# One program block in place of four stages for an attention and expert kernel on eight cores

## The diff under test

All four stages become one block: the buffers are laid by hand into one area, some over others that are dead by then, and the semaphores count through. The router has fewer operations: both halves of the logits are added, and divided by the temperature, by one matmul with a small matrix (`halves`), ranks come from one subtraction and one comparison with a constant (1e-30 where the other expert is earlier, else 0), exp is 2/(1-t)-1 with t the tanh, and the second normalisation of the fallback goes. The first gates of an expert stage are issued as soon as the transposed rows are split, ahead of the logits; the rest of the router runs in the first two steps. The statistics of the router in attention a are taken tile by tile. Half of the pieces are split within the steps of experts 1, the low-rank products too. Attention b's first scores are issued ahead of the last two down products of experts 1, and its last value product and output within the first steps of experts 2. The matmuls on zeros at the three borders go.

```diff
@@ Router: logits back to rows, distances, ranks, weights
     def pe_logits_back(self):
-        pe, e = self.nc.tensor, 2 * EXPERTS
-        pe.wait_ge(self.lg_saved, 1)
+        pe, e = self.nc.tensor, EXPERTS
+        pe.wait_ge(self.lg_saved, self.base["lg_saved"] + 1)
         pe.sem_inc(self.keep["passed"], 1)
         for j in range(self.n):
-            ins = pe.transpose(self.banks[-1][:, j * e:(j + 1) * e], self.b["lg"][:, j * P:(j + 1) * P],
-                               self.keep["ident"][0:e, 0:e])
+            ins = pe.matmul(self.banks[1][:, j * e:(j + 1) * e], self.b["lg"][:, j * P:(j + 1) * P],
+                            self.keep["halves"][:], start=True, stop=True)
         ins.then_inc(self.lgT_ready, 1)
+    def act_tanh_logits(self):
+        act = self.nc.scalar
+        act.wait_ge(self.lgT_ready, self.base["lgT_ready"] + 1)
+        act.activation(self.part("th"), self.z(), ACT.Tanh, scale=0.5).then_inc(self.th_done, 1)
...
-    def dve_logits(self):
-        dve, v, e = self.nc.vector, self.part, EXPERTS
-        dve.wait_ge(self.lgT_ready, 1)
-        lgT = self.banks[-1][:, 0:self.n * 2 * e].rearrange("p (j e) -> p j e", e=2 * e)
-        dve.tensor_copy(v("lg2"), lgT).then_inc(self.lgT_saved, 1)
-        dve.wait_ge(self.lgT_saved, 1)
-        self.link(dve.tensor_tensor(v("z0"), v("lg2")[:, :, 0:e], v("lg2")[:, :, e:], ALU.add))
-        dve.tensor_scalar(v("z"), v("z0"), self.keep["inv_temp"][:, 0:1], None, ALU.mult).then_inc(self.z_done, 1)
...
     def dve_distance(self):
         dve, v = self.nc.vector, self.part
-        dve.wait_ge(self.th_done, 1)
-        self.link(dve.tensor_scalar(v("sig"), v("th"), 0.5, 0.5, ALU.mult, ALU.add))
-        self.link(dve.tensor_scalar(v("diff"), v("sig"), GOLD_C, None, ALU.subtract))
-        dve.scalar_tensor_tensor(v("dist"), v("diff"), -1.0, v("diff"), ALU.mult, ALU.max).then_inc(self.dist_done, 1)
-        self.link(dve.tensor_scalar(v("below"), v("z"), 0.0, None, ALU.is_le))
-        self.link(dve.scalar_tensor_tensor(v("zone"), v("z"), LOGIT_LO, v("below"), ALU.is_ge, ALU.mult))
+        dve.wait_ge(self.th_done, self.base["th_done"] + 1)
+        self.link(dve.tensor_scalar(v("off"), v("th"), 0.5, 0.5 - GOLD_C, ALU.mult, ALU.add))
+        dve.scalar_tensor_tensor(v("dist"), v("off"), -1.0, v("off"), ALU.mult, ALU.max).then_inc(self.dist_done, 1)
+        self.link(dve.tensor_scalar(v("below"), self.z(), 0.0, None, ALU.is_le))
+        ins = dve.scalar_tensor_tensor(v("zone"), self.z(), LOGIT_LO, v("below"), ALU.is_ge, ALU.mult)
+        ins.then_inc(self.lgT_read, 1)
...
-        self.link(dve.tensor_tensor(v("closer"), d_j, d_i, ALU.is_lt))
-        self.link(dve.tensor_tensor(v("tied"), d_j, d_i, ALU.is_equal))
-        self.link(dve.tensor_tensor(v("tied_first").rearrange(flat), v("tied").rearrange(flat),
-                                    self.keep["tril"][:].unsqueeze(1).to_broadcast([P, n, e * e]), ALU.mult))
-        self.link(dve.tensor_tensor(v("ahead"), v("closer"), v("tied_first"), ALU.add))
+        dve.wait_ge(self.dist_done, self.base["dist_done"] + 1)
+        self.link(dve.tensor_tensor(v("apart"), d_j, d_i, ALU.subtract))
+        self.link(dve.tensor_tensor(v("ahead").rearrange(flat), v("apart").rearrange(flat),
+                                    self.keep["earlier"][:].unsqueeze(1).to_broadcast([P, n, e * e]), ALU.is_lt))
         self.link(dve.tensor_reduce(v("rank"), v("ahead"), AX.X, ALU.add))
     def dve_exponentials(self):
         dve, v = self.nc.vector, self.part
-        dve.wait_ge(self.te_done, 2)
-        self.link(dve.tensor_scalar(v("num"), v("te"), 1.0, None, ALU.add))
+        dve.wait_ge(self.te_done, self.base["te_done"] + 2)
         self.link(dve.tensor_scalar(v("den"), v("te"), -1.0, 1.0, ALU.mult, ALU.add))
         self.link(dve.reciprocal(v("rden"), v("den")))
-        self.link(dve.tensor_tensor(v("ex"), v("num"), v("rden"), ALU.mult))
-    def dve_fall_back(self):
+        self.link(dve.tensor_scalar(v("ex"), v("rden"), 2.0, -1.0, ALU.mult, ALU.add))
+    def dve_weights(self):
         dve, v = self.nc.vector, self.part
+        dve.wait_ge(self.lgT_read, self.base["lgT_read"] + 1)
         self.link(dve.tensor_tensor(v("w_in"), v("ex")[:, 0], v("zone"), ALU.mult))
+        self.link(dve.scalar_tensor_tensor(v("fb"), v("rank"), 2.0, v("ex")[:, 1], ALU.is_lt, ALU.mult))
         self.link(dve.tensor_reduce(v("w_sum"), v("w_in"), AX.X, ALU.add))
-        self.link(dve.tensor_scalar(v("none"), v("w_sum"), 1e-8, None, ALU.is_lt))
-        self.link(dve.scalar_tensor_tensor(v("fb"), v("rank"), 2.0, v("ex")[:, 1], ALU.is_lt, ALU.mult))
-    def dve_closest(self):
-        dve, v = self.nc.vector, self.part
-        self.link(dve.tensor_reduce(v("fb_sum"), v("fb"), AX.X, ALU.add))
-        self.link(dve.tensor_scalar(v("fb_clip"), v("fb_sum"), 1e-8, None, ALU.max))
-        self.link(dve.reciprocal(v("fb_r"), v("fb_clip")))
-        self.link(dve.tensor_tensor(v("fb_gate"), v("fb_r"), v("none"), ALU.mult))
-    def dve_weights(self):
-        dve, v = self.nc.vector, self.part
-        self.link(dve.tensor_tensor(v("fb_w"), v("fb"), self.per_token("fb_gate"), ALU.mult))
+        self.link(dve.scalar_tensor_tensor(v("fb_w"), self.per_token("w_sum"), 1e-8, v("fb"), ALU.is_lt, ALU.mult))
         self.link(dve.tensor_tensor(v("w_all"), v("w_in"), v("fb_w"), ALU.add))
         self.link(dve.tensor_reduce(v("all_sum"), v("w_all"), AX.X, ALU.add))
-        self.link(dve.tensor_scalar(v("all_clip"), v("all_sum"), 1e-8, None, ALU.max))
-        self.link(dve.reciprocal(v("all_r"), v("all_clip")))
+        self.link(dve.reciprocal(v("all_r"), v("all_sum")))
         self.link(dve.tensor_tensor(self.w_fin[:, 0:self.n], v("w_all"), self.per_token("all_r"), ALU.mult))
@@ the matmuls on zeros that go (TensorE program of each old stage)
-                spin(pe, keep, s_ps[0][:], 26)
...
-                    spin(pe, keep, gate_ps[0][:], 10)
...
-                spin(pe, keep, pT_ps[:, 0:512], 5)
...
-                spin(pe, keep, pT_ps[:, 0:512], 4)
...
-                spin(pe, keep, pT_ps[:, 0:512], 3)
...
-                spin(pe, keep, pT_ps[:, 0:512], 15)
...
@@ build: the four stages, each with a block of its own, go; one block comes
-        with ExitStack() as first:
-            router = Router(nc, first, "f1_ra", keep, BLOCKS_1[0][0], xT_a, keep["w_fin"][0])
-            attention_a(nc, keep, io, router)
-            with ExitStack() as second:
-                proj = ProjectionB(nc, second, keep)
-                experts(nc, keep, "f1", BLOCKS_1, router, attn_b=proj, io=io)
-                router = Router(nc, first, "f2_ra", keep, BLOCKS_2[0][0], xT_a, keep["w_fin"][0])
-                attend_b(nc, keep, proj, router)
-            experts(nc, keep, "f2", BLOCKS_2, router, out=out)
...
+        with nc.Block() as block:
...
@@ build: GpSimd
+                a.pool_start()
+                for n in range(0, 6):
+                    pieces.pool_lo(n)
+                x1.pool_scale(0)
+                for n in range(6, 9):
+                    pieces.pool_lo(n)
+                x1.pool_scale(1)
+                x1.pool_scale(2)
+                for n in range(9, 15):
+                    pieces.pool_lo(n)
+                y1.pool_scale(0)
+                for n in range(15, PIECES):
+                    pieces.pool_lo(n)
...
@@ build: VectorE
+                for i in range(TILES - 1):
                     if i >= 1:
+                        a.dve_normalize_values(i - 1)
+                    a.dve_transpose_p(i)
+                    if i == TILES - 2:
+                        a.dve_add_values(i - 1)
+                        dve.wait_ge(a.x_added, i)
+                        x1.dve_statistics(i - 1)
+                    a.dve_subtract_max(i + 1)
+                    if i + 2 < TILES:
+                        a.dve_transpose_qk(i + 2)
+                    if 1 <= i < TILES - 2:
+                        a.dve_add_values(i - 1)
+                        dve.wait_ge(a.x_added, i)
+                        x1.dve_statistics(i - 1)
+                x1.dve_normalize(0)
+                x1.dve_normalize(1)
+                x1.dve_normalize(2)
+                a.dve_transpose_p(TILES - 1)
+                a.dve_normalize_values(TILES - 2)
+                x1.dve_lo(0)
+                a.dve_add_values(TILES - 2)
+                x1.dve_lo(1)
+                a.dve_normalize_values(TILES - 1)
+                for m in range(MIDS):
+                    dve.memset(f.mid_hi[m][:, 0:PAD].bitcast(F32), 0.0).then_inc(f.pad_set, 1)
+                    dve.memset(f.mid_lo[m][:, 0:PAD].bitcast(F32), 0.0).then_inc(f.pad_set, 1)
+                a.dve_add_values(TILES - 1)
+                for s in range(S):
+                    e1.dve_mid(0, s)
+                    if s == 1:
+                        x1.dve_ranks()
+                        x1.dve_exponentials()
+                    if s == 12:
```

(275 more changed lines are left out.)

2212 lines of the change are left out of this document (1069 added, 1143 removed).

## The computation

```python
x = x + attn_a(layernorm(x))     # groups of 32 tokens, half of the heads shifted by 16
x = x + ffn(layernorm(x))
x = x + attn_b(layernorm(x))     # windows of 64 tokens and 16 first tokens, rotary, 4 key heads
x = x + ffn(layernorm(x))        # the same weights again

def ffn(x):                      # D = 256, E = 8 experts, F = 256, NL = 2 with low rank, R = 64
    weights = _router_weights(x, Wr, temperature)
    gate = einsum('btd,edf->ebtf', x, Wg); up = einsum('btd,edf->ebtf', x, Wu)
    gate[:NL] += einsum('btd,edr,erf->ebtf', x, Ga, Gb); up[:NL] += einsum('btd,edr,erf->ebtf', x, Ua, Ub)
    mid = silu(gate) * up
    out = einsum('ebtf,efd->ebtd', mid, Wd)
    out[:NL] += einsum('ebtf,efr,erd->ebtd', mid[:NL], Da, Db)
    return einsum('bte,ebtd->btd', weights, out)

def _router_weights(x, Wr, temperature):
    inhibition = sigmoid(x @ Wr / temperature)
    in_zone = (inhibition >= GOLDEN_LOWER) & (inhibition <= 0.5)
    distance = abs(inhibition - 1 / e)
    w = exp(-distance / 0.1) * in_zone
    fb = exp(-distance / 0.3); fb_w = fb * top2_mask(fb); fb_w = fb_w / fb_w.sum()
    w = where(w.sum() < 1e-8, fb_w, w)
    return w / max(w.sum(), 1e-8)
```

## Where the time went without the edit

| | |
|---|---|
| median of 3 runs | 313.9 us (312.78 to 316.6) |
| the profiled execution, time | 313.07 us |
| its span, slowest core (core 7) | 311.2 us |
| spans of the 8 cores | 306.3 to 311.2 us |
| granted TensorE clock, mean of core 7 | 0.939 |
| busy: TensorE, VectorE, ScalarE, GpSimd | 272.5 (88%), 202.5 (65%), 116.7 (37%), 71.3 (23%) us |

### Its profile

One profiled execution on the slowest core, in us unless ns is written; L12 is line 12 of the kernel. 1 busy time (PEld: TensorE's weight loads), 2 busy tenths in 40 slices (PEclk: granted clock), 3 DMA queues, 4 the chain that ended last, 5 costly groups with the idle time before them and its releaser, 6 DMA issues. The chain is left out here.

```text
span 311.2 us, 7354 instructions; the slowest of 8 cores (306.3 to 311.2 us)
## 1 busy us (share of the span) xinstructions
PE 272.5 (88%) x2901; PEld 230.6 (74%) x2901; DVE 202.5 (65%) x536; ACT 116.7 (37%) x277; POOL 71.3 (23%) x106
## 2 busy tenths in 40 slices
PE   8689959389799999999999786898886999899994
PEld 3346746264699999999998444776646999899994
DVE  3617587488648647876567369789357665985553
ACT  1216550332333333232434266575233343334331
POOL 0302891834002000010323337564300100000000
PEclk9799985758979999999999999799998999999999
DMA  6880363000500000000000111100000000010001
GB/s 169 261 283 11 105 205 104 2 2 2 161 0 3 0 2 0 2 1 3 1 2 0 33 36 28 27 0 2 2 0 4 0 2 0 2 35 2 0 2 35
DMA packets 8442, 11.91 MB, mean 38 GB/s; under 512 B 1174, under 2 KB 4535, under 8 KB 8408
## 3 DMA queue, kind: packets, MB, share of 16 engines
q1 hardware_dynamic: 7644, 11.22, 11.7%
q10 hardware_dynamic: 764, 0.23, 0.5%
HBM read 10.00 MB, written 0.52 MB: 34 GB/s over the span
## 5 line engine op out<-in xcount | busy, mean ns | idle before, releaser
L930 ACT CAST f_mid_hi<-f_mid 128x256 fp32r<-128x256 f32 (+1 forms) x64 | 27.3, 427 | 68.4 <-DVE f_mid L1000 68.4
L1060 PE MATMUL f_out_ps<-keep_w_hi,f_mid_hi 128*128 128x256 f32 x144 | 42.3, 294 | 8.0 <-DVE f_mid_lo L1023 8.0
L1000 DVE TENSOR_TENSOR f_mid<-f_up_ps,f_silu 128x256 f32<-128x256 f32 (+1 forms) x64 | 28.6, 447 | 26.0 <-ACT f_silu L925 20.9
L1023 DVE TENSOR_TENSOR f_mid_lo<-f_mid,f_mid_hi 128x256 fp32r<-128x256 f32 (+1 forms) x64 | 28.8, 450 | 22.9 <-ACT f_mid_hi L930 22.5
L1060 PE MATMUL f_out_ps<-keep_w_lo,f_mid_hi 128*128 128x256 f32 x144 | 41.1, 285 | 0.0
L1060 PE MATMUL f_out_ps<-keep_w_hi,f_mid_lo 128*128 128x256 f32 x144 | 41.0, 285 | 0.0
L925 ACT ACTIVATE f_silu<-f_gate_ps 128x256 f32<-128x256 f32 (+1 forms) x64 | 25.9, 404 | 37.2 <-PE f_gate_ps L1060 37.1
L476 POOL TENSOR_TENSOR keep_w_lo<-aa_stage,keep_w_hi 128x512 fp32r<-128x512 f32 x24 | 30.2, 1293 | 31.5 <-ACT keep_w_hi L502 31.5
L980 DVE SCALAR_TENSOR_TENSOR keep_x<-f_out_ps,keep_w_fin,keep_x 128x256 f32<-128x256 f32 x72 | 33.7, 478 | 4.3 <-PE f_out_ps L1060 2.7
L1060 PEld LDWEIGHTS f_out_ps<-keep_w_hi,f_mid_hi 128*128 128x128 f32 x144 | 27.9, 194 | 10.0 <-DVE f_mid_lo L1023 7.4
L1060 PEld LDWEIGHTS f_out_ps<-keep_w_hi,f_mid_lo 128*128 128x128 f32 x144 | 27.9, 194 | 0.0
(11 more groups left out here) (230 smaller groups left out, 637.6 us busy)
## 6 DMA issues: line engine op xcount, KB each, us to landing
aa_stage<-in_pieces SPq DMA_DIRECT2D x8, 768.0 KB, 9.3
aa_wa<-in_wa SPq DMA_DIRECT2D x1, 768.0 KB, 8.8
out<-keep_x SPq DMA_DIRECT2D x4, 128.0 KB, 1.7
keep_x<-in_x SPq DMA_DIRECT2D x1, 384.0 KB, 5.9
aa_lowA<-in_lowA SPq DMA_DIRECT2D x1, 384.0 KB, 13.9
aa_lowB<-in_lowB SPq DMA_DIRECT2D x1, 384.0 KB, 15.9
ab_w<-in_wb SPq DMA_DIRECT2D x1, 384.0 KB, 3.3
at_vw<-ab_v SPq DMA_DIRECT2D x4, 96.0 KB, 2.2
```

The source lines that it names most:

```text
L930: act.copy(mid_hi[s % MIDS][:, cols], mid[k][:, cols]).then_inc(hi_done, 1)
L1000: dve.tensor_tensor(mid[k][:, cols], up_ps[k][:, cols], silu[k][:, cols], ALU.mult).then_inc(mid_done, 1)
L1023: dve.tensor_tensor(mid_lo[s % MIDS][:, cols], mid[k][:, cols], mid_hi[s % MIDS][:, cols].bitcast(F32), ALU.subtract).then_inc(lo_done, 1)
L1060: ins = pe.matmul(out_ap, a, b, start=(n == 1), stop=(n == 3 * len(pairs)))
```

## Measured

Run time went down by 3.5%.

| | before | after |
|---|---|---|
| median | 314.25 us of 4 runs (312.78 to 316.6) | 302.66 us of 4 runs (300.97 to 308.44) |
| the profiled execution, time | 313.07 us | 302.56 us |
| its span, slowest core | 311.2 us (core 7) | 300.7 us (core 2) |
| busy: TensorE, VectorE | 272.5, 202.5 us | 262.7, 188.3 us |

The ratio of the times is 0.9645, with a 95% interval of 0.9606 to 0.9683: faster by 10 to 12 us, 11.6 by the medians, where 21 were forecast. 302.66 us lies inside the forecast's range of 283 to 304 us, 1.3 us from its slow end. (A time of 308.44 us, in which one die ran at a lower clock, counts in the median and not in the ratio.)

The account below looks back on a forecast made before the run. TensorE was taken to be held up by other engines' chains and stage ends, and itself the limit inside expert steps. Savings 9 + 8 + 4 = 21 us from 313.9 gave 293 us, range 283 to 304 us.

Parts of the forecast that it names:

- the sum of 21 us: Whole kernel: 9 us ahead of experts 1, 8 us ahead of attention b, 4 us ahead of experts 2.
- border 1: Attention a to experts 1: 5 us of row waits and 10.5 us before the gates go, less 6.6: 9 us.
- border 2: Experts 1 to attention b: scores right behind the last up matmul, not 11.8 us later; VectorE keeps a share: 8 us.
- border 3: Attention b to experts 2: the 5.5 us from split rows to first gate goes, less 1.5 moved matmuls: 4 us.
- Work moved into the steps: Expert steps: three low-rank pairs, 3.6 us, and logits and last attention matmuls, 3 us, are moved, not saved: 6.6 us.
- The shorter router helps little; I count nothing: Start of both expert stages: VectorE has the router beside the first steps, so its shorter chain was counted as nothing.
- The slower way: Both expert stages start at low clock, first additions await the router: about 10 us each beyond the gain, 320 us; slower 0.03.

## Afterwards

### Why the prediction came out half right

The kernel got faster, by 11.6 us, because the empty time at the stages' borders went. In medians over the cores, the first gate of experts 1 starts 16.4 us earlier, and attention b's first scores come 1.0 us behind the last up matmul instead of 11.8. It got no faster than that mainly because attention b then took 4.9 us more: work on late rows and keys stood in the engines' queues ahead of the next scores, and the clock fell in the waits. The range of 283 to 304 us held by its width, with 302.66 us 1.3 us inside its slow end; the sum of 21 us was nearly double what came, and all three borders gave less than forecast. In the trace, border by border:

| us | forecast | measured |
|---|---|---|
| border 1: gates earlier, less what experts 1 grew by | 15.5 - 6.6 = 9 | 16.4 - 10.3 = 6.1 |
| border 2: scores earlier, less what attention b grew by up to its split rows | 8 | 10.8 - 9.1 = 1.7 |
| border 3: gates earlier, less what experts 2 grew by | 5.5 - 1.5 = 4 | 4.2 - 1.4 = 2.8 |

Putting single parts back showed what they are worth net of what follows: the first gates behind the router, without matmuls on zeros, +4.1 us (306.78 us; with 26 of them +6.8 us, 309.49); attention b's scores behind the late rows +2.7 us (305.38, with an interval that overlaps the change's); the gates of experts 2 behind their router +0.5 us (303.12, not told apart from 302.66). The shorter router (18 operations of VectorE instead of 31) holds these up: with each of the four chains lengthened by twelve operations (2.5 us) the kernel took 316.29 us, 13.6 more, and all gain was gone. No run has the old chain in the new order, so that the shorter one saved as much isn't shown. The other 4.3 us have no run of their own: attention a's statistics by tile and its later pieces, 6.0 of the first gate's 16.4 us, were not undone alone.

Point by point:

- **Border 1, 5 us from attention a and 10.5 from split rows to gates: sized right.** The split rows came 6.0 us earlier, and the gates follow them at once instead of after 10.5 us. Which of the two moves in attention a gave the 6.0 is open.
- **Work moved into the steps, 6.6 us: too small.** Experts 1 took 10.3 us more. The first four steps took 17.8 us instead of 13.9, with the clock at 0.50 for their first 4 to 6 us (+3.9); the next fourteen, which hold the low-rank pairs, +3.5, as the forecast's 3.6; the rest +2.9, about 2.2 of it a wait for the first rows of attention b. The estimate had counted durations, and neither clock nor waits.
- **Border 2, 8 us: this is the step that failed.** The forecast said that scores right behind the last up matmul save 8 of 11.8 us, as only the share of VectorE, taken for the limit of attention b, comes back. The scores came 10.8 us earlier, and attention b, from first scores to the gates of experts 2, grew by 4.9: 12.1 in the pipeline, 7.2 regained at its end, 4.2 of them at the third border. VectorE was not the limit: it was busy 40.0 of 56.3 us there, and TensorE stood idle for 14.8 us, before for 8.8 (and ran 3.4 us of matmuls on zeros at the end). The waits were places in queues: TensorE and ScalarE take work in program order, and late rows, keys and copies stood ahead of the next scores. Two such pieces moved gave 6.3 us (296.31 us, ratio to before 0.9447 [0.9407, 0.9487]), and attention b took 49.6 us instead of 56.7; on the two cores compared 2.4 us of that are shorter waits, and 4.2 are the same matmuls at a granted clock of 0.97 instead of 0.88. The forecast had neither. Moving the late rows themselves, or 14 matmuls on zeros in the wait for them, gave the kernel nothing (303.57 and 303.26 us), though each shortened attention b by 3 us on some of the cores: on the others, the slowest among them, a lower clock cost 3.2 to 3.4 us.
- **Border 3, 4 us: 2.8 in the trace, but not by the early gates.** From split rows to gates are 1.3 us instead of 5.5, and experts 2 take 1.4 us more. With the gates held back the first four steps took 8.8 us instead of 12.5, as the router's operations, the last value product and the output then stand ahead of them: the early start itself is worth 0.5 us. The same steps took 11.6 us before, with a longer chain of the router and, on six cores, a clock of 0.50 for a part of them; which of the two gave the rest, no run tells.
- **"The shorter router helps little; I count nothing": not borne out.** Beside the first steps VectorE has router and expert products in one queue, and TensorE waits for the low part of a product behind them (2.07 us ahead of the first down matmul of experts 1). With the chain 2.5 us longer the start of experts 1 took 1.9 us more, that of experts 2 2.9, and the middle of the two stages, where the second routers run, 3.7 and 4.4. So it is on the path, not beside it.
- **The slower way (low clock at the start, additions waiting for the router): it happened, in small.** The gates of experts 1 did start at 0.50, but were back at 1.00 after 4 to 6 us, and the first four steps took 3.9 us more with all else, not 10; those of experts 2 started at 1.00.

The Trainium skill says in "Perfetto Trace Analysis", section "Tensor Engine Instruction (MATMUL, LD_WEIGHTS)", that ScalarE, VectorE and GpSimd keep strict order in their queues and that TensorE can only pull weight loads ahead of running matmuls. The trace agrees: attention b's scores at 197.76 us (the sixth unit's) started only behind two key transposes that had waited 2.06 us for GpSimd.

### What to carry to other kernels

When a border between stages is overlapped, the time isn't won until the next stage's pipeline has been looked at unit by unit: write down when each unit's first matmul starts, before and after, and where the steps grow, look at what stands in the in-order queue ahead of it. Work of late arrivals belongs behind what the pipeline needs next; two moved pieces were worth 6.3 us, more than half of the whole change. Look at the cores one by one too: a move that helps some of them is worth nothing while the slowest does not gain. A chain of small operations that is put beside the steps of a busy stage can be on the path with its full length (here 1.9 to 4.4 us for 2.5 us added), and starting matmuls ahead of it only helps as far as that chain allows.

### What the runs showed of the hardware

- Matmuls on zeros ahead of the gates cost more than they gave: the 26 ran back to back from 63.4 us, more than half of that time at a clock of 0.50, and took 8.50 us; the kernel without them was 2.7 us faster by the medians (306.78 against 309.49 us; the intervals overlap), though its gates began at the lower level.
- The clock fell behind waits of 2 to 3 us inside a stage: after a wait of 3.15 us four projection matmuls took 2.77 us, where the same four for the other tile took 1.53, and eight transposes 3 us behind a wait of 2.03 us took 1.91 instead of 1.04.
- What the clock costs can be read from cores of one run with equal idle time: with zeros in the wait TensorE was idle 11.7 us in attention b on two cores, and busy 41.95 us at a granted clock of 0.94 on one and 45.17 us at 0.88 on the other; attention b took 53.7 and 56.9 us. With the late keys moved all eight cores took about 49.6.
- Twelve linked operations of VectorE on 24 columns took 2.51 us, 0.21 each; one of them alone is listed with 0.18 us, and one on 192 columns with 0.35.
